# Bias products of the key and value weights from row chunks weighted and summed on VectorE

## The edit

For the key and the value weights, VectorE multiplies each of the four row chunks of the raw weight (128 rows by 512 columns) by the matching ln_b values and adds them up into one 128x512 tile, which lies in v32. TensorE then sums that tile over its 128 rows by four matmuls against a column of ones. The key chunks are weighted right after the key maximum, the value chunks right after statistics(1). The key product keeps its place after item (0, 2), in one turn in place of two; the value product moves from after item (0, 5) to after item (0, 6). The query bias stays as it was. The value eviction (0, 8) and the load of w_fc get the waits that go with it.

```diff
         if i == 2:
-            turns += [("b", K, 0), ("b", K, 1)]
+            turns.append(("b", K, 0))
...
-        if i == 5:
-            turns += [("b", V, 0), ("b", V, 1)]
+        if i == 6:
+            turns.append(("b", V, 0))
...
+        spread_rows = {K: v32[:, 0], V: v32[:, 1]}
...
-                            sp.wait_ge(s_tp, AT["b", V, 1] + 1)
+                            sp.wait_ge(s_spread, 2 * KT)
...
+                            elif i == QK_PER:
+                                act.wait_ge(s_tp, AT["b", V, 0] + 1)
...
+                def weigh_rows(m):
+
+                    dve.wait_ge(ld_w[m], 16)
+                    for k in range(KT):
+                        if k == 0:
+                            nc.vector.tensor_scalar(spread_rows[m], raw[:, m, k], vecs[:, 1, k:k + 1], None, ALU.mult).then_inc(s_spread, 1)
+                        else:
+                            dve.wait_ge(s_spread, KT * (m - K) + k)
+                            nc.vector.scalar_tensor_tensor(spread_rows[m], raw[:, m, k], vecs[:, 1, k:k + 1], spread_rows[m],
+                                                           ALU.mult, ALU.add).then_inc(s_spread, 1)
...
-                    nc.vector.tensor_tensor(to, tps[:, e % RING, 0:2], vecs[:, 2 + m, c], ALU.add).then_inc(s_tr, 1)
+                    nc.vector.tensor_tensor(to, tps[:, e % RING, 0:2 if m == Q else KT], vecs[:, 2 + m, c], ALU.add).then_inc(s_tr, 1)
...
                 whole_maximum(K, gained[:, 1])
+                weigh_rows(K)
...
                             statistics(1)
+                            weigh_rows(V)
...
+                def bias_of_sums(m):
+
+                    pe.wait_ge(s_spread, KT * (m - K + 1))
+                    bank = turn(("b", m, 0))
+                    for mt in range(KT):
+                        last = nc.tensor.matmul(bank[:, mt:mt + 1], spread_rows[m][:, mt * P:(mt + 1) * P], ones[:, 0:1], start=True, stop=True)
+                    last.then_inc(s_tp, 1)
...
-                                bias(what[1], what[2])
+                                bias(what[1], what[2]) if what[1] == Q else bias_of_sums(what[1])
```

More of the change, by code:

```diff
@@ L250, in front_block @@
         s_vb, s_vbw = sem("s_vb"), sem("s_vbw")
+        s_spread = sem("s_spread")
         s_stat, s_mean = sem("s_stat"), sem("s_mean")
@@ L454, in _ @@
                             if g == 0 and mt == 0:
-                                act.wait_ge(s_tr, OTHER["b", m, 1] + 1)
+                                act.wait_ge(s_tr, OTHER["b", m, 1 if m == Q else 0] + 1)
                             nc.scalar.activation(qk32[:, i % RING], pjs[:, i % RING], ACT.Identity, scale=kept["unscale"][:, m:m + 1],
@@ L532, in bias @@
                 def bias(m, half):
-                    e, c = AT["b", m, half], slice(2 * half, 2 * half + 2)
+                    e, c = AT["b", m, half], slice(2 * half, 2 * half + 2) if m == Q else slice(0, KT)
                     dve.wait_ge(s_tp, e + 1)
                     to = qk_bias[:, m, c] if m < V else vb[:, c]
-                    nc.vector.tensor_tensor(to, tps[:, e % RING, 0:2], vecs[:, 2 + m, c], ALU.add).then_inc(s_tr, 1)
+                    nc.vector.tensor_tensor(to, tps[:, e % RING, 0:2 if m == Q else KT], vecs[:, 2 + m, c], ALU.add).then_inc(s_tr, 1)
                 def split_rows(k):
@@ L659, in _ @@
                         if (g, i) == (1, 0):
-                            dve.wait_ge(s_tr, OTHER["b", V, 1] + 1)
+                            dve.wait_ge(s_tr, OTHER["b", V, 0] + 1)
                             nc.vector.tensor_copy(vb_wide[:], vb[:].rearrange("p (k a) -> p k a", a=1).to_broadcast([P, KT, P])).then_inc(s_vbw, 1)
```

## What the kernel has to compute

```python
xn = _layernorm(x)
mu, var = mean(xn), mean(square(xn - mu))
Xn = (xn - mu) * rsqrt(var + EPS) * ln_g + ln_b
Q, K, V = Xn @ Wq + bq, Xn @ Wk + bk, Xn @ Wv + bv
A = softmax(where(causal, Q K^T / sqrt(32), -inf))
s = (A V) @ Wo + bo
h = square(relu(xn @ ternary(w_fc).T))
out = x + s * silu(h @ ternary(w_proj).T)
```

## Baseline

| what | value |
|---|---|
| time, median of 3 | 1648.32 us (1648.27 to 1649.44) |
| profiled execution, its own time | 1651.32 us |
| span of the profiled execution | 1649.5 us |
| TensorE busy | 1592.3 us (97%) |
| VectorE busy | 1160.2 us (70%) |
| ScalarE busy | 938.4 us (57%) |
| GpSimd busy | 1056.0 us (64%) |

### Its profile

How to read it: one execution, slowest core, us unless ns; L and a number is a source line. 1 busy time by engine, 2 the same in 40 slices (tenths; PEclk the granted TensorE clock), 3 DMA queues, 4 the chain that set the end, 5 groups by cost and what they waited for, 6 DMA issues and landing times.

```text
span 1649.5 us, 28806 instructions
## 1 busy us (share of the span) xinstructions
PE 1592.3 (97%) x10801; PEld 737.0 (45%) x10801; DVE 1160.2 (70%) x2493; ACT 938.4 (57%) x1941; POOL 1056.0 (64%) x551
## 2 busy tenths in 40 slices
PE   6899998989999999999999999999999999998998
PEld 4555554534344444444444444444444444443433
DVE  6574545559877877877687778777776777675657
ACT  4355333326575666668576766665665657565640
POOL 2123335106894999499679949895989599985200
PEclk9899999989999999999999999999999999999999
DMA  5455453351013101310321032114213322211225
GB/s 200 150 154 189 137 186 105 122 160 40 33 30 103 36 30 39 78 43 24 88 58 36 14 103 94 62 48 133 68 55 94 87 81 68 77 40 65 84 83 179
DMA packets 118307, 143.44 MB, mean 87 GB/s; under 512 B 8580, under 2 KB 84376, under 8 KB 118168
## 3 DMA queue, kind: packets, MB, share of 16 engines
q1 hardware_dynamic: 118168, 141.60, 27.7%
HBM read 83.63 MB, written 57.67 MB: 86 GB/s over the span
## 4 chain that ended last, share of the span: by engine, by line
PE 60%; POOL 13%; DVE 3%; issue 2%; ACT 0%; DMA 0%; SPq 0%; POOLq 0%; DVEq 0%; ACTq 0%
PE o_ps L1176 13%; PE mx_ps L108 12%; PE st_ps L1140 12%; POOL acc L1370 11%; PE ff_ps L1241 7%; PE ff_ps L1225 6%; PE mx_ps L1194 4%; PE mx_ps L1210 4%; PE st_ps L1143 2%; PE mx_ps L1190 1%; DVE mx L118 1%; DVE den L1444 1%; POOL o L1381 1%; POOL s_tl L1376 0%; DVE acc L1475 0%
## 5 line engine op out<-in xcount | busy, mean ns | idle before, releaser
L1302 ACT ACTIVATE w<-st_ps 128x512 f32<-128x512 f32 (+1 forms) x1152 | 596.1, 571 | 383.4 <-PE st_ps L1140 212.1
L1370 POOL TENSOR_TENSOR acc<-acc,w 128x2048 f32<-128x2048 f32 x142 | 643.2, 4530 | 5.7
L118 DVE TENSOR_REDUCE mx<-mx_ps 128x1 f32<-128x512 f32 x752 | 502.8, 685 | 132.3 <-PE mx_ps L108 124.4
L108 PE MATMUL mx_ps<-kb,qc 96*128 96x512 f16 (+2 forms) x1232 | 423.0, 353 | 6.2 <-PEq L259 5.2
L1140 PE MATMUL st_ps<-qc,kb 98*128 98x512 f16 (+3 forms) x1280 | 355.7, 351 | 8.4 <-ACT w L1302 8.0
L1176 PE MATMUL o_ps<-w,vq 128*32 128x512 f32 (+3 forms) x2560 | 294.9, 542 | 0.0
L116 DVE CUSTOM_DVE_ANT_0 mx_ps<-mx_ps,mask_qk 128x128 f32<-128x128 f32 x480 | 235.8, 495 | 56.2 <-PE mx_ps L108 53.5
L1376 POOL TENSOR_TENSOR s_tl<-q,s_hd 128x256 f16<-128x256 f32 x160 | 111.6, 700 | 223.1 <-ACT s_hd L1331 223.0
L108 PEld LDWEIGHTS mx_ps<-kb,qc 96*128 96x128 f16 x1232 | 117.7, 97 | 216.3 <-DVE mx L118 68.3
L1140 PEld LDWEIGHTS st_ps<-qc,kb 98*128 98x128 f16 x1280 | 118.6, 99 | 163.4 <-ACT w L1302 91.3
L1225 PE MATMUL ff_ps<-xf,fc_T 128*128 128x256 f16 x1280 | 188.9, 272 | 0.0
(11 more groups left out here) (155 smaller groups left out, 1844.3 us busy)
## 6 DMA issues: line engine op xcount, KB each, us to landing
xin<-in_L_attn_X SPq DMA_DIRECT2D x8, 1024.0 KB, 6.9
qk_split<-qk_head SPq DMA_DIRECT2D x64, 128.0 KB
qk_split<-qk_tail SPq DMA_DIRECT2D x64, 128.0 KB
v_split<-v SPq DMA_DIRECT2D x32, 256.0 KB, 4.1
qc<-qk_split SPq DMA_DIRECT2D x32, 256.0 KB, 3.9
vq<-v_split SPq DMA_DIRECT2D x16, 512.0 KB, 5.2
xf<-xf_split SPq DMA_DIRECT2D x16, 512.0 KB, 3.7
gate<-g SPq DMA_DIRECT2D x32, 256.0 KB, 2.1
```

The source lines that it names most:

```text
L108: return nc.tensor.matmul(bank[:, 0:w], q[0:96, h, i * P:(i + 1) * P], k[0:96, h, 0:w], start=True, stop=True)
L118: return nc.vector.tensor_reduce(mx[:, k % 2, c, JT * h + i:JT * h + i + 1], bank[:, 0:w], AX.X, ALU.max)
L1302: nc.scalar.activation(w32[:, n % W_RING, h, 0:cols], st_ps[:, (HQ * n + h) % 3, 0:cols], ACT.Exp, scale=SCALE).then_inc(s_exp, 1)
L1370: nc.gpsimd.tensor_tensor(acc[:], first[:], w32[:, n % W_RING], ALU.add).then_inc(s_add, 1)
```

## Timing with the edit

The kernel needs nearly the same time, 0.33% less.

| | before | after |
|---|---|---|
| median of 12 executions, us | 1650.87 (1648.27 to 1653.23) | 1644.39 (1643.07 to 1648.65) |
| ratio | | 0.9967, 95% interval 0.9958 to 0.9976 |
| profiled execution, own time, us | 1651.32 | 1648.65 |
| span of it, us | 1649.5 | 1646.9 |

What follows compares the result with a forecast made beforehand. No single engine was taken as the limit in the first 65 us; TensorE and VectorE wait for each other. Value tails 3.4 us earlier, carried to the end, gave 1644.9 us, 8 in 10 between 1642.6 and 1647.6.

Steps and rivals of the forecast that it cites:

- No single engine is the limit: First 65 us of the front block: TensorE waits for VectorE's scales and tails, VectorE for projections TensorE reaches late.
- the value tails gate group 1: Value tails gate item (0,8), then the second group's normalisation, for whose result TensorE waited 1.50 us.
- TensorE alone is some 8 to 9 us earlier: By item (0,7), from both weights' removed products and item (0,3) at full clock; not all passed on.
- The key passes, "about 0.3 us": VectorE's key passes fit the wait for the query bias and cost about 0.3 us.
- VectorE's queue, "2.7 us added": Value passes ahead of the value scale add 2.7 us; VectorE needs 11.4 us, so the scale comes about 2 us earlier.
- From the scale to the tails, 5.4 us: Value head, another head, item (0,6)'s eviction and the split take some 5.4 us; tails near 55.6 us instead of 59.0.
- After that nothing is changed, and the 3.4 us should reach the end: Behind the second group's normalisation, the value tails' 3.4 us lead should last to the kernel's end.
- The rival: Value scale past 52 us, TensorE idle, lower clock in items (0,7) to (0,9): 3.5 us lost, 1652.0 us; slower 0.07.

## Looking back

### Why the prediction was right, and where its steps were off

**The main cause.** The kernel gained 5.4 us (4.0 to 6.9) because TensorE left the key bias turn after item (0,2) sooner and ran the next item at full clock. In the traces the turn went from 3.71 to 0.81 us and item (0,3) from 4.04 to 2.58 us, 4.4 us together. This brought forward the scale of the value weights, then their tails on VectorE (the value tails, from 59.01 to 54.33 us) and the second group's transposes (from 64.40 to 59.79 us). With the key half of the change alone the kernel was 5.3 us faster than before (3.3 to 7.4); with only the key products cut to a quarter on TensorE and nothing given to VectorE, 4.3 us faster (2.8 to 5.6); with the discarded key products put back into the changed kernel, all of the gain was gone (ratio 1.0014, 0.9999 to 1.0028).

**The time.** 1644.9 us was forecast and 1644.39 measured, in the range of 1642.6 to 1647.6. The closeness is partly luck. The forecast took 3.4 us from 1648.32, the median of three executions; over twelve the kernel before has 1650.87, and the gain is 5.4 us. 3.4 lies below the interval of the gain.

**"No single engine is the limit" there, and the value tails gate group 1.** Right. TensorE still waited for the normalised rows of the second group, 1.72 us after and 1.50 before, and every variant that gained began its value tails at 54.0 to 55.2 us, while those without a gain began theirs at 58.0 to 59.3. What comes behind the tails isn't fixed by them, though. With the value products only moved by one item the tails came 1.03 us earlier than before, but item (1,0) 3.84 us earlier, since item (0,9) ran at full clock in that execution (2.59 us for 4.76); the time didn't differ from the kernel before (ratio 0.9997, 0.9984 to 1.0009).

**"TensorE alone is some 8 to 9 us earlier", from both weights.** The size was right: item (0,7) begins at 48.93 us and not at 57.12, 8.2 us earlier, 0.56 of it from an earlier start of that execution. But half of it pays nothing that the times show. The value half alone made the kernel 2.3 us slower (0.8 to 4.0), and the key half alone gave as much as both. With the key half in place, the sixteen value products ran from 44.56 to 48.2 us, ahead of the value head at 48.99, and the value tails began at 55.21 us against 54.33 with both halves. The forecast did say that not all of it is passed on, but it didn't say which half. Four products were put at 0.5 us; they take 0.95, since the 32 rows before were sixteen products.

**The key passes, "about 0.3 us".** With the key half alone the key head began at 34.16 us and before at 33.88, 0.3 us later, as forecast. With both halves the key tails began no later than before (34.01 for 34.63, with a start that was 0.56 earlier).

**VectorE's queue, "2.7 us added".** The value passes took 3.5 us and delayed the value head by only 1.0 us: with one chunk weighted instead of four it came 4.34 us after the variance and not 5.38. VectorE would have waited for GpSimd, which made the head of item (0,4) only after a power that waits for the variance. The forecast took VectorE's waits for waits on late projections alone. The value scale was forecast 2 us earlier and came 2.9 earlier, of which 0.56 is the earlier start.

**From the scale to the tails, 5.4 us.** 5.05 us measured (49.28 to 54.33). So the tails came 4.7 us earlier, or 4.1 without the start, where 3.4 was forecast. What the forecast left out is why the tails gain more than the scale. Before the change the tails began 6.86 us behind the value head, since they waited for item (0,6), which stood on TensorE behind the sixteen value products and ran at a granted clock of 0.68. There are two ways to the tails, over item (0,6) on TensorE and over the scale and ScalarE's head, and the later one counts. Taking the key products off TensorE shortens both. Weighting the value rows shortens the first and lengthens the second: by itself it put the head 1.25 us later (53.40 for 52.15), and the tails 0.56 us earlier (58.45 for 59.01).

**"After that nothing is changed, and the 3.4 us should reach the end".** This step missed in the traces. A lead of 5.19 us at item (1,0) became 3.50 at item (2,5) and 2.32 at item (6,3), because these two items ran at a lower clock than before: 4.28 us at 0.60 for 2.59 at 1.00, and 5.12 us at 0.50 for 3.96 at 0.65. It can go the other way too: with the key products cut on TensorE alone, both items ran at full clock, and the lead rose from 4.31 us at item (1,0) to 5.99 behind item (6,3). The timed executions gave 5.4 us, more than this pair's 2.6; how the same lead fares in them can't be seen, because only the mean clock is known of them.

**The rival**, that a longer VectorE queue makes the value scale late: the first half of it is what the value half does by itself, where the value head came 1.25 us later than before. But the tails and item (1,0) weren't late there (0.56 and 0.25 us earlier), so this isn't shown to be the reason for the 2.3 us by which that kernel was slower. With the key half in front the scale wasn't late either. That the slower side of this rival is bought by the clock, as the forecast had it, isn't shown. Its 3.5 us on 1648.32 make 1651.8 and not 1652.0.

**Not settled.** Why the value half alone costs 2.3 us when its profiled execution begins group 1 within 0.3 us of the kernel before. How the 5.4 us divide between the lead of group 0 and the clock of later stretches. At a like mean clock a part is left: the changed kernel's ten executions at 0.987 to 0.990 took 1643.1 to 1646.1 us, and with the key products put back four at 0.988 took 1646.8 to 1648.0, on average 3.0 us more. Moving the value products by one item, alone, made no difference that can be measured.

### What to carry to other kernels

When work is taken off an engine in two places, ask of each place which wait ends last behind it: here the same products taken out of one turn were worth the whole gain and out of another nothing that the times show. Count with them the item that runs right behind a stretch of one-column products, since it ran at a lower clock here (0.62 and 0.68 of the full one). Passes moved to another engine are priced by what that engine would have waited for at that spot, not by their length: 3.5 us of them cost 1.0 here.

### What the runs showed of the hardware

- Behind a stretch of one-column fp32 products the granted clock was low, though TensorE had no gap. Item (0,3), behind sixteen key products, had 0.62 of the full clock on average before the change, 1.00 after it, and 0.50, which is 1.2 GHz of 2.4, in the variant with the products put back. Item (0,6), behind sixteen value products, had 0.68 before and 0.60 with the key half alone. The section "What's actually happening" of the page "TensorE: Matmul & The Clock Gate" of the Trainium skill tells of these two levels and says that the gate follows how busy the array has been. The traces agree on the levels; in the key turn of the kernel before, the profile counts TensorE as busy throughout, and the clock fell all the same.
- The same item can get either clock in two executions or two variants. Item (2,5) had 1.00 before and 0.60 after the change, both times behind a wait of TensorE of 1.95 us; item (6,3), behind a wait of 3.64 us, had 0.65 before and 0.50 after.
- The same kernel's executions differ by their clock: the changed kernel took 1648.5 and 1648.7 us at a mean granted clock of 0.983, 1645.6 to 1646.1 at 0.987, and 1643.1 to 1644.4 us at 0.989 or 0.990. The variant with the key products put back fell into two groups, eight executions of 1652.2 to 1653.7 us at 0.982 to 0.984 and four of 1646.8 to 1648.0 us at 0.988. One profiled execution of such a kernel can stand for either.
